# Embedding lookup, pairwise products and MLP on one core: each table and first-layer load as two transfers, split at a multiple of 16 rows

**Profiler page.** The page is one execution under the profiler, slowest core; times in us unless marked ns, Lnnn a source line. Parts: engine busy times, 40 slices in busy tenths (PEclk is TensorE's granted clock), DMA queues, the critical chain, the costliest instruction groups (busy, mean ns, idle before and its releaser), DMA issues.

```text
span 453.9 us, 8416 instructions
## 1 busy us (share of the span) xinstructions
PE 372.9 (82%) x2740; PEld 345.7 (76%) x2740; DVE 305.8 (67%) x719; ACT 183.3 (40%) x304; POOL 303.8 (67%) x317
## 2 busy tenths in 40 slices
PE   0652555799998999899988998999989998998577
PEld 0642555698987899689978996989878996997376
DVE  3565505989768886888688968797688867435250
ACT  1117630542444334632455146424443345435152
POOL 5777605777677767777777777777777776777300
PEclk9966865999999999999999999999999999999599
DMA  4645693422125921293225421441269221222100
GB/s 110 179 162 179 173 81 59 131 53 58 38 54 70 133 49 47 60 92 99 53 51 83 111 56 48 79 122 46 53 63 120 69 53 46 55 52 54 29 1 0
DMA packets 28189, 34.85 MB, mean 77 GB/s; under 512 B 12975, under 2 KB 21815, under 8 KB 28174
## 3 DMA queue, kind: packets, MB, share of 16 engines
q1 hardware_dynamic: 18190, 14.19, 20.4%
q0 software_dynamic: 9984, 20.47, 16.7%
HBM read 34.63 MB, written 0.01 MB: 76 GB/s over the span
## 4 chain that ended last, share of the span: by engine, by line
PE 54%; DVE 13%; DMA 12%; ACT 8%; issue 7%; SPq 5%; POOL 1%; POOLq 0%; ACTq 0%; DVEq 0%
PE gram_ps L649 19%; PE emb_ps L622 16%; PE mlp_ps L675 8%; DVE blocks L503 6%; DMA blocks<-in_tbl 6%; PE mlp_ps L683 5%; ACT blocks L395 5%; DMA ids_b<-in_ids_mm 3%; PE gram_ps L639 3%; ACT embT L369 3%; SPq L276 2%; DMA rows<-in_tbl,idx 2%; DVE turned L512 2%; DVE onehot L486 1%; DVE z L527 1%
## 5 line engine op out<-in xcount | busy, mean ns | idle before, releaser
L331 POOL DMA_INDIRECT rows<-in_tbl,idx x304 | 295.9, 973 | 117.5 <-DMA rows<-in_tbl,idx 86.9
L622 PE MATMUL emb_ps<-onehot,parts 125*128 125x256 f32 x960 | 130.2, 297 | 33.9 <-ACT parts L349 20.6
L622 PEld LDWEIGHTS emb_ps<-onehot,parts 125*128 125x128 f32 x960 | 124.6, 202 | 35.8 <-ACT parts L349 21.4
L486 DVE TENSOR_SCALAR onehot<-ids_f,row_of 128x256 fp32r<-128x256 f32 x464 | 143.9, 383 | 9.2 <-PE emb_ps L622 8.6
L649 PE MATMUL gram_ps<-embT 128*123 128x104 f32 x1024 | 124.6, 281 | 23.5 <-DVE embT L496 11.4
L649 PEld LDWEIGHTS gram_ps<-embT 128*123 128x123 f32 x1024 | 119.6, 195 | 31.8 <-DVE embT L496 12.7
L395 ACT ACTIVATE blocks<-gram_ps 27x208 f32<-27x208 f32 x128 | 67.8, 530 | 99.2 <-PE gram_ps L649 98.0
L503 DVE COPY blocks<-gram_ps 27x208 f32<-27x208 f32 x128 | 65.9, 515 | 46.9 <-PE gram_ps L649 45.2
L380 ACT ACTIVATE h<-mlp_ps,b_sb 128x256 f32<-128x256 f32 x42 | 17.6, 471 | 68.1 <-PE mlp_ps L675 53.6
L365 ACT ACTIVATE embT<-emb_ps 128x512 f32<-128x512 f32 x22 | 24.1, 1098 | 46.1 <-PE emb_ps L622 46.1
L496 DVE COPY embT<-gram_ps 128x512 f32<-128x512 f32 x32 | 31.7, 1032 | 13.5 <-PE gram_ps L639 13.4
(11 more groups left out here) (46 smaller groups left out, 144.6 us busy)
## 6 DMA issues: line engine op xcount, KB each, us to landing
ids_b<-in_ids_mm SPq DMA_DIRECT2D x7, 1024.0 KB
rows<-in_tbl,idx POOLq DMA_INDIRECT x304, 2.5
turned<-in_tbl SPq DMA_DIRECT2D x4, 500.0 KB
h<-in_tbl SPq DMA_DIRECT2D x2, 500.0 KB
blocks<-in_tbl SPq DMA_DIRECT2D x2, 500.0 KB
ids_b<-in_ids_mm SPq DMA_DIRECT2D x1, 768.0 KB
w_sb<-in_W_top SPq DMA_DIRECT2D x1, 512.0 KB
idx<-in_ids SPq DMA_DIRECT2D x16, 13.5 KB, 1.6
```

The lines of the kernel that those rows point to most:

```text
L331: pool.indirect_dma_start(rows[:, t, n, :], None, tables[f], bass.IndirectOffsetOnAxis(idx[:, t, f:f + 1], 0), engine_sem=gathers_written) ...
L486: last = nc.vector.tensor_scalar(onehot[:, k % OH, c, :], ids_f[:, k, :], row_of[:, c:c + 1], None, ALU.is_equal)
L622: last = nc.tensor.matmul(emb_ps[k % 2][:, m * W:(m + 1) * W], parts[0:MP, f, part, c * D:(c + 1) * D], onehot[0:MP, f % OH, c, :], start= ...
```

**Starting point.**

| | before |
|---|---|
| time, median of 3 (lowest to highest) | 455.84 us (454.64 to 455.99) |
| the profiled execution's own time | 455.73 us |
| its span | 453.9 us |
| mean granted TensorE clock | 0.944 |

**Computes.**

```python
e = jnp.stack([tbl_f[ids[:, f]] for f in range(27)], axis=1)   # (2048, 27, 128), f32
dot = jnp.einsum('bnd,bmd->bnm', e, e)
z = dot.reshape(2048, 27 * 27)[:, idx]       # the 351 pairs i < j
h = jnp.concatenate([z, dense_ctx], axis=1)  # (2048, 367)
h = jnp.maximum(h @ W_top1 + b_top1, 0.0)    # W_top1: (367, 512)
h = jnp.maximum(h @ W_top2 + b_top2, 0.0)    # W_top2: (512, 256)
y = h @ W_top3                               # (2048, 1)
```

**Change tried.** Every table load (125 rows) and every load of a chunk of first-layer weights (128, 122 and 117 rows) goes as one transfer of the rows up to a multiple of 16 and a second one of the rest, if there is a rest: 125 as 112 and 13, 122 as 112 and 10, 117 as 112 and 5, and 128 stays one. The waits count the second completion.

```diff
--- before.py
+++ after.py
@@ -235,6 +235,13 @@
             return (sb_view(blocks, t * NJ * G + GS * s, [[4, 2], [1, 4], [G, NJ]], q * 32, NF),
                     src[:, :, :, q * NJ:(q + 1) * NJ])
 
+        def load_in_two(eng, dst, src, landed):
+
+            n = src.shape[0]
+            for a, b in ((0, n // 16 * 16), (n // 16 * 16, n)):
+                if a < b:
+                    eng.dma_start(dst[a:b, :], src[a:b, :]).then_inc(landed, 16)
+
         block = ctx.enter_context(nc.Block())
 
         @block.sync
@@ -252,7 +259,7 @@
 
             def load_table(k):
                 src = tables[MM_TABLES[k]].rearrange("(p c) d -> p (c d)", c=CH)
-                sp.dma_start(stage[k % STAGES][0:MP, :], src).then_inc(s_stage[k % STAGES], 16)
+                load_in_two(sp, stage[k % STAGES], src, s_stage[k % STAGES])
 
             def store_y(p):
                 sp.dma_start(out[bass.ts(p, W), :].rearrange("n o -> o n"), y[:]).then_inc(s_out, 16)
@@ -273,7 +280,7 @@
             sp.dma_start(ident[:], ident_in).then_inc(s_const, 16)
             for c in range(KCH):
                 at = sum(K1[:c])
-                sp.dma_start(w1_sb[0:K1[c], c, :], W1[at:at + K1[c], :]).then_inc(s_w1, 16)
+                load_in_two(sp, w1_sb[:, c, :], W1[at:at + K1[c], :], s_w1)
             sp.dma_start(w2_sb[:], W2.rearrange("(k p) n -> p k n", p=P)).then_inc(s_const, 16)
             with nc.allow_non_contiguous_dma(reason="short vectors, once"):
                 sp.dma_start(w3_sb[:], W3.rearrange("(k p) n -> p (k n)", p=P)).then_inc(s_const, 16)
@@ -345,7 +352,7 @@
         def _(act):
             def split_high(k):
 
-                act.wait_ge(s_stage[k % STAGES], 16 * (k // STAGES + 1))
+                act.wait_ge(s_stage[k % STAGES], 32 * (k // STAGES + 1))
                 nc.scalar.activation(parts[0:MP, k, 0, :], stage[k % STAGES][0:MP, :], ACT.Copy).then_inc(s_high, 1)
 
             def make_onehot(f):
@@ -462,7 +469,7 @@
         def _(dve):
             def split_low(k):
 
-                dve.wait_ge(s_stage[k % STAGES], 16 * (k // STAGES + 1))
+                dve.wait_ge(s_stage[k % STAGES], 32 * (k // STAGES + 1))
                 dve.wait_ge(s_high, k + 1)
                 nc.vector.tensor_tensor(parts[0:MP, k, 1, :], stage[k % STAGES][0:MP, :],
                                         parts[0:MP, k, 0, :].bitcast(F32), ALU.subtract).then_inc(s_low, 1)
@@ -664,7 +671,7 @@
                 if step == 0:
                     transpose_z(p, 1)
                 elif step == 1:
-                    pe.wait_ge(s_w1, 16 * KCH)
+                    pe.wait_ge(s_w1, 16 * sum(1 + (n % 16 > 0) for n in K1))
                     pe.wait_ge(s_const, 16 * 5)
                     for job in (2, 3):
```

**Predicted.** The start was taken as the bound, TensorE's lookups waiting for slow table transfers. First gram 24 us earlier, less 1 to 2 us for contention and later pacing: 455.8 - 23 = 433 us, range 427 to 444.

**After the run.** Faster: a run takes 3.7% less time than it did.

| | before | after |
|---|---|---|
| time, median of 4 runs each (lowest to highest) | 455.47 us (454.64 to 455.99) | 438.59 us (436.62 to 439.84) |
| ratio to before, 95% interval | | 0.9627 (0.9587 to 0.9667) |
| span of the profiled execution | 453.9 us | 434.8 us |
| its own time | 455.73 us | 436.62 us |
| mean granted TensorE clock | 0.944 | 0.965 |

16.9 us were gained; 23 had been forecast.

What follows compares the result with a forecast made beforehand.

Steps and rivals of the forecast that it cites:

- 23 had been forecast: Whole kernel: 24 us earlier start less 1 to 2 us for contention and later pacing, 455.8 - 23 = 433 us.
- The cause: Table loads at the start: 125 rows occupy about five DMA engines, 112 fill all sixteen with 13 more beside them.
- A table takes 1.5 to 3 us: Table loads at the start: each 500 KB table takes 1.5 to 3 us instead of about 4.5.
- The weights: First-layer weight loads behind the tables: the 122-row chunk (2 times 61) would be worse than the tables; no time given.
- Last table near 28, second ids near 45: SyncE's queue: last table goes out near 24, lands near 28 instead of 50; second ids near 45, before 69.8.
- The stretch between the two: Weights, short vectors and second ids behind the last table: took 19.7 us, 15 to 18 of it kept.
- hardly cut the gain: GpSimd resumes near 55 instead of 71.42; 274 gathers of 1.25 us reach 397, 27 before the old end.
- its 24 us: Second pair's start: convert, moves and first gram, at 73 before, start near 48 to 49, 24 us earlier.
- The other side: Transfers at the start already spread over all engines: nothing lands earlier, ten issues add about 1 us, 457; slower 0.03.

**Why the prediction was right on the cause and a third too high on the gain.**

**The cause, right.** The change gained 16.9 us (455.47 to 438.59), and the reason is that a load of 125 rows kept only about five of the 16 DMA engines busy, whereas 112 rows and 13 rows keep some 12 busy beside the gathers. The prediction read this from a DMA share of 0.45 with 4.5 us for each 500 KB table. After the change the share in the same stretch is 1.04, and tables follow each other 2.7 to 3.2 us apart. The test of it: with each table still cut in two, but at 115 rows (five times 23), the kernel took 454.43 us, not distinguishable from the 455.54 of before, with a share of 0.47; cut at 112, with the weights whole as well, it took 444.17. So neither the second transfer nor the extra queue entry matters, only how the rows are dealt out. By the Trainium skill, "DMA: Bandwidth & Descriptors", section "Why a DMA increments its semaphore by 16 and not by 1", a transfer from such a queue runs on the largest number of engines, up to 16, that divides the size of its slowest dimension (leaving out dimensions of size 1) on both sides: by that rule five for 125 and 115, two for 122, sixteen for 112. The trace agrees for 125 and 115 rows, where the table packets add up to 4.5 and 4.9 busy engines, and with 112 and 13 rows they add up to 12.5; no run here isolates 122.

**A table takes 1.5 to 3 us: at the upper edge.** It was 2.7 to 3.2. The engines do not stay as fast when more of them work: one 4096-byte packet took 159 ns with about five engines on tables and 239 ns with about twelve, so 4.5 us fell by a factor of 1.4 to 1.7, not by 16/5.

**The weights, right in kind.** The prediction named the chunk of 122 rows as worse than the tables, but put no time to it. Split alone it gave 1.8 us (453.75 against 455.54, within noise). With the tables split alone the kernel took 444.17 us, so the weights' part on top of the tables is worth some 5 us of 16.9: the ids of the second pair of tiles (the second ids, below) are converted from 58.90 us with whole weight chunks and from 52.21 with split ones. What looks nearly worthless behind a slow transfer can carry close to a third of the gain once that is gone.

**Last table near 28, second ids near 45: missed, by 6 and 7 us.** The last table landed at 34.1 us and the second ids at 52.2. The stretch between the two was forecast at 15 to 18 us and was 18.1, so the miss lies ahead of it, in the tables. The prediction let the last table leave near 24, paced only by the splits into high and low parts, and named nothing of the 768 KB of ids of the first pair, which stand between the second and the third table on the queue and landed at 20.0 us (21.2 before the change). In them every partition reads the same few rows of 1 KB. With both ids transfers reading different rows, sizes and packets unchanged, the first pair's ids landed at 15.8 us, the third table was copied 4.4 us earlier, and the last one left at 24.0, as forecast, and landed at 29.6. The second ids alone, read from different rows, took 10.9 us from issue to conversion instead of 18.0.

**GpSimd's gathers "hardly cut the gain": wrong, and this caps the result.** The prediction let GpSimd resume near 55 us, which it did (55.18), counted 274 gathers of 1.25 us from there and came to 397 us, 27 before the old end of the gathers (424.4). In the changed kernel they end at 406.1. From the first of them that is 351 us, 1.28 us each, since now and then one starts only 2 to 2.5 us after the one before; the term was too small by 8 us. The kernel before showed it: there the same 274 gathers took 353 us, from 71.42 to 424.4. Started at 55 and at that pace they end 16.4 us earlier than before, nearly the 16.9 that was measured.

For GpSimd's gathers set the end of this kernel before the change too. What the change shortened was the long pause in them, between the gathers of the first and of the second pair of tiles (a second one, 2.68 us at 119 us, fell away too; what pauses are left are 1.54 us at most):

| | GpSimd's pause, us | resumes at | last gather starts at | span |
|---|---|---|---|---|
| before | 16.88 | 71.42 | 423.49 | 453.9 |
| tables cut at 115 | 15.93 | 70.91 | 422.71 | 452.6 |
| weights split alone | 13.08 | 69.90 | 421.38 | 451.4 |
| tables split alone | 8.30 | 61.93 | 412.49 | 442.7 |
| the change, one profile | none | 55.18 | 405.15 | 434.8 |
| the change, another | 2.76 | 56.23 | 406.15 | 437.1 |
| second ids from different rows | none | 53.69 | 403.99 | 434.4 |
| both ids from different rows | none | 54.87 | 404.25 | 435.2 |

From the start of the last gather to the end of the span it is 29.7 to 31.0 us in every row, and TensorE waits for that gather's rows. What ends the pause are the row numbers for the next pair's gathers, a load of 13.5 KB that SyncE issues behind the second ids. In the five profiles with a pause GpSimd resumes 1.06 to 1.07 us after that load's last semaphore record: before the change at 70.35, with the tables alone at 60.86, with the change at 55.17 in the profile with a rest of the pause. With the second ids read from different rows it landed at 47.6, and GpSimd did not pause. So slow tables held up the weights, the second ids and these row numbers in turn, and GpSimd with them; the first gram (the pairwise products), by which the prediction added up its 24 us, is not what decides the end. The two kernels with ids from different rows have it 6 and 12 us earlier than the changed kernel measured beside them (438.79 us), and take 436.42 and 437.29 us.

Of the 5.6 us by which the forecast was low, some 2.4 are the ids, which left a rest of the pause, and some 3 are the gathers' pace: with no pause left at all the time is 436 to 437, not 433.

**The other side** (nothing lands earlier, ten extra issues cost 1 us, 457) did not come. SyncE's queue did get more to issue, 0.76 us for both parts of a table where it was 0.26, and 2.04 us for the five weight transfers. Three of the ten extra entries, each some 0.45 us, stand between the issue of the last table and that of the second ids, on the profile's chain: an estimate of some 1.3 us from these rows, paid out of the gain and not measured by a run of its own.

**What to carry to other kernels.**

Read the DMA share beside the time of a large load: where a load takes long while the engines are 0.45 busy, it may be spread over too few of them, and its row count is the first suspect; here a cut at 112 of 125 rows made such loads about one and a half times as fast, and a cut at 115 made no measurable difference. Then, before adding up the gain, look for the engine whose last instruction the end waits for, and follow it back: here GpSimd's gathers ran almost without a break but for one long pause, and what a faster start can give is little more than that pause. Once it was gone, a first gram 6 us earlier still was worth nothing further. Take the pace of such a chain from its whole length in the profile (353 us for 274) and not from the usual distance of two instructions (1.25 us). And price the pieces in the order in which they queue, since the weights were worth 1.8 us behind whole tables, within the noise, and some 5 behind split ones.

**What the runs showed of the hardware beyond that.**

- A transfer in which all 128 partitions read the same 1 KB rows is slow: from 12 to 18 us, with the first pair's ids on the queue, the changed kernel moved 92 GB/s, gathers included. Where these ids come from different rows they landed at 15.8 us instead of 20.0, the tables behind them followed, and the queues moved 287 GB/s in that stretch.

```profile
12.00:18.00 6.00, 5.00 (x29) 4.44 (x28) 3.81 (x10) 0.98 (x1) 4.77 (x5) 1.00 0.61 92
```

```profile
12.00:18.00 6.00, 5.63 (x29) 5.16 (x28) 5.96 (x16) 1.18 (x2) 4.78 (x5) 1.00 1.07 287
```

  The DMA share says little in such a stretch: a second profile of the changed kernel has 1.01 there and moves 90 GB/s, the kernel with the tables split alone 0.38 and 86 GB/s. Why the shared rows are slow was not tried: both the repeated address and the small region that is read are candidates.
- With the engines full of table loads and gathers (a share of 1.02 and more from 18 to 30 us) the changed kernel's queues moved 273 to 279 GB/s together, and a packet of 4096 bytes took half as long again (239 ns against 159) as with five engines on the tables.
